# When the int32 weights are copied to bf16 scratch: all at once before attention, or a quarter in each head group

## The edit

The twelve copies are no longer issued in one row behind the first group's weights. They are collected in a list, a quarter of each of the three matrices at a time, and group g issues the three copies of quarter g on the GpSimd queue at the point between its norms and its attention, after a wait for TensorE to have finished the group's projections and norms. The weights of the next group come behind them in the same queue. The number that the feed-forward stages wait for is taken after the last group's copies.

```diff
     d_wg0 = QG.dma(dW0, wuv0_sb[:, :, :],
                    w_uv[:, 0:HG * VD].rearrange("(c p) f -> p c f", p=128))
 
+    cast_pieces = []
     for j in range(4):
-        QG.dma(dD2, g_scr[j * 1408:(j + 1) * 1408, :], wq_gate[j * 1408:(j + 1) * 1408, :])
-    for j in range(4):
-        QG.dma(dD2, u_scr[j * 1408:(j + 1) * 1408, :], wq_up[j * 1408:(j + 1) * 1408, :])
-    for j in range(4):
-        QG.dma(dD2, d_scr[j * 512:(j + 1) * 512, :], wq_down[j * 512:(j + 1) * 512, :])
-    d_d2d = dD2.n
+        cast_pieces.append((g_scr[j * 1408:(j + 1) * 1408, :],
+                            wq_gate[j * 1408:(j + 1) * 1408, :]))
+        cast_pieces.append((u_scr[j * 1408:(j + 1) * 1408, :],
+                            wq_up[j * 1408:(j + 1) * 1408, :]))
+        cast_pieces.append((d_scr[j * 512:(j + 1) * 512, :],
+                            wq_down[j * 512:(j + 1) * 512, :]))
...
         if grp != 0:
             al.free("wuv_sb", "wuk_sb", "wuq_sb")
 
+        QG.wait(tS, tS.n)
+        for dst_p, src_p in cast_pieces[grp * 3:(grp + 1) * 3]:
+            QG.dma(dD2, dst_p, src_p)
+        if grp == NGRP - 1:
+            d_d2d = dD2.n
         QT.wait(dB, dB.n)
```

## The program it belongs to

```python
x = x + _L0_attn_ref(_layernorm(x), w_dq, g_q, w_uq, w_dkv, w_kr, g_kv, w_uk, w_uv, w_o)
x = x + _L0_ffn_ref(_layernorm(x), wq_gate, s_gate, wq_up, s_up, wq_down, s_down)

# attention
q  = rmsnorm(x @ w_dq, g_q) @ w_uq                 # 16 heads of 128 + 64 (rotary)
kv = rmsnorm(x @ w_dkv, g_kv)
k_nope, v = kv @ w_uk, kv @ w_uv
k_pe = apply_rope(x @ w_kr)
out = softmax(causal(q k^T * scale)) v @ w_o

# feed-forward
W    = (wq.astype(float32) - 128.0) * scale[:, None]
y    = qlinear(silu(qlinear(x, wq_gate)) * qlinear(x, wq_up), wq_down)
```

## The kernel as it stood

| what | value |
|---|---|
| median time of two runs | 4069.7 us (4031.8 and 4107.6) |
| the profiled execution's own time | 4018.48 us |
| span of the slowest core in it (core 4) | 4016.5 us |
| PE busy | 2084.0 us (52%) |
| DVE busy / ACT busy | 911.1 us (23%) / 558.9 us (14%) |
| chain that ended last: PE / DVE / another core or an unknown queue / DMA | 45% / 17% / 12% / 10% |
| DMA share, 700 to 1300 us | 1.01 of 16 engines, 113 GB/s |
| PE busy, 700 to 1300 us | 108.6 us |
| DMA share, 1500 to 2450 us | 0.03, 6 GB/s |

### Its profile

How to read it: one execution, slowest core, us unless ns; L and a number is a source line. 1 busy time by engine, 2 the same in 40 slices (tenths; PEclk the granted TensorE clock), 3 DMA queues, 4 the chain that set the end, 5 groups by cost and what they waited for, 6 DMA issues and landing times.

```text
span 4016.5 us, 26794 instructions; the slowest of 8 cores (3985.8 to 4016.5 us)
## 1 busy us (share of the span) xinstructions
PE 2084.0 (52%) x8174; PEld 792.2 (20%) x8330; DVE 911.1 (23%) x1224; ACT 558.9 (14%) x731; POOL 23.9 (1%) x36
## 2 busy tenths in 40 slices
PE   0222212000055475475557547476888888877555
PEld 0111100000021122122112112132333333333222
DVE  5211222000024235244434524131000000100111
ACT  1122122000000240241133034121000001000000
POOL 0000000000000000000000000000000000000000
PEclk9966556555577697698779769787999999998778
DMA  2222244999999200100100000643333323123333
GB/s 34 53 63 63 63 95 92 119 111 110 111 110 112 34 1 3 23 1 2 24 1 1 2 1 1 140 134 82 63 63 61 65 48 72 38 66 84 78 82 79
DMA packets 374105, 239.73 MB, mean 60 GB/s; under 512 B 344596, under 2 KB 355988, under 8 KB 366741
## 3 DMA queue, kind: packets, MB, share of 16 engines
q0 software_dynamic: 17936, 92.01, 18.9%
q1 hardware_dynamic: 356038, 146.00, 15.8%
HBM read 226.03 MB, written 85.98 MB: 78 GB/s over the span
## 4 chain that ended last, share of the span: by engine, by line
PE 45%; DVE 17%; another core or an unknown queue 12%; DMA 10%; ACT 7%; issue 6%; SPq 2%; DVEq 1%; ACTq 0%; POOL 0%; POOLq 0%
PE ps_u__153 L985 4%; PE ps_g__150 L985 4%; PE ps_u__152 L985 4%; PE ps_g__151 L985 4%; DMA xst__34<-x_full 2%; DMA x1r__141<-x_scr 2%; ACT p_sb__73 L799 2%; DVE act_sb__144 L1001 2%; DMA qpe_ext__66<-rpqbf__77 2%; SPq L75 2%; DVE rec_sb__74 L814 1%; DVE p_sb__73 L806 1%; DVE st__37 L335 1%; DMA wo_sb__128<-w_o 1%
## 5 line engine op out<-in xcount | busy, mean ns | idle before, releaser
L472 PE MATMUL ps_c__56<-hwin__38,wdq_sb__55 128*128 128x512 bf16 x30 | 10.7, 534 | 559.9 <-DMA hwin__38<-hst__35 559.9
L387 PE MATMUL ps_c__49<-hwin__38,wdkv_sb__45 128*128 128x512 bf16 x61 | 21.8, 535 | 356.4 <-DMA hwin__38<-hst__35 356.4
L806 DVE TENSOR_TENSOR p_sb__73<-p_sb__73,masks__17 128x512 bf16<-128x512 bf16 x256 | 108.9, 425 | 314.6 <-ACT p_sb__73 L799 311.9
L985 PE MATMUL ps_g__150<-h2T__129,slab__145 128*128 128x512 bf16 x690 | 160.1, 382 | 13.2 <-DMA slab__145<-g_scr 11.4
L985 PE MATMUL ps_u__153<-h2T__129,slab__146 128*128 128x512 bf16 x689 | 157.7, 379 | 4.5 <-issue 1.1
L985 PE MATMUL ps_u__152<-h2T__129,slab__146 128*128 128x512 bf16 x690 | 158.0, 379 | 3.7 <-issue 0.7
L985 PE MATMUL ps_g__151<-h2T__129,slab__145 128*128 128x512 bf16 x689 | 158.0, 379 | 0.7
L1001 DVE SCALAR_TENSOR_TENSOR act_sb__144<-ps_u__152,sup_c__8,gate_sb__147 128x512 bf16<-128x512 f32 x44 | 33.0, 751 | 512.2 <-PE ps_u__152 L985 507.8
L491 DVE RECIPROCAL rrow__43<-rrow__43 1x512 f32<-1x512 f32 x2 | 6.7, 3342 | 506.7 <-ACT rrow__43 L488 506.7
L472 PEld LDWEIGHTS ps_c__56<-hwin__38,wdq_sb__55 128*128 128x128 bf16 x32 | 4.0, 130 | 568.8 <-issue 568.0
L1045 PE MATMUL ps_d__156<-dslab__148,act_sb__144 128*128 128x512 bf16 x91 | 35.9, 394 | 137.5 <-DMA dslab__148<-d_scr 137.5
(11 more groups left out here) (474 smaller groups left out, 3587.9 us busy)
## 6 DMA issues: line engine op xcount, KB each, us to landing
g_scr<-wq_gate POOLq DMA_DIRECT2D x4, 5632.0 KB, 136.4
u_scr<-wq_up POOLq DMA_DIRECT2D x4, 5632.0 KB, 344.0
d_scr<-wq_down POOLq DMA_DIRECT2D x4, 5632.0 KB, 551.0
xst__34<-x_full SPq DMA_DIRECT2D x16, 1024.0 KB, 5.7
xst__34<-x_q SPq DMA_DIRECT2D x8, 1024.0 KB, 5.6
xqst__130<-x_q SPq DMA_DIRECT2D x8, 1024.0 KB, 5.6
wo_sb__128<-w_o POOLq DMA_DIRECT2D x2, 4096.0 KB, 36.1
x_scr<-x1st__131 SPq DMA_DIRECT2D x8, 1024.0 KB, 3.8
```

Source lines behind the costliest of these rows:

```text
L806: dep_v = QV.op(lambda v, pbuf=pbuf, midx=midx: v.tensor_mul(p_sb[:, pbuf:pbuf + 1, :], p_sb[:, pbuf:pbuf + 1, :], masks[:, midx:midx + 1, ...
L985: return t.matmul(pp[:, :], slab[sb_i][:, c:c + 1, hcl * 128:(hcl + 1) * 128], h2T[:, c:c + 1, nt * 512:(nt + 1) * 512], start=(c == 0), s ...
```

## On the chip

Faster: a run takes 9.0% less time than it did.

The changed kernel took 3678.51 us (median of 11 runs) against 4039.62 us (10 runs of the kernel before). The ratio is 0.9102, 95% interval 0.9088 to 0.9117, so 8.8 to 9.1% less; the medians differ by 361 us. The medians are of all runs, the ratio only of those in which neither half of the cores ran at a markedly lower clock. The profiled execution took 3680.99 us; its slowest core is core 0 with a span of 3678.9 us, where before it was core 4. This pair of profiled executions differs by 338 us (4018.48 - 3680.99), 24 us less than the medians do: before, the profiled execution took 21 us less than the median, after, 2 us more.

The account below looks back on a forecast made before the run. Where the change acts, TensorE was taken as bound by data, waiting for transposes slowed by casts. Gain 433 us (421 window, some 12 first group) less 113 gives 320; 4018 - 320 = 3698; predicted 3695 us, range 3640 to 3775.

Parts of the forecast that it names:

- the transposes were the sufferer: Second query window: its fourth transpose, issued at 689.80 just after the casts began, crawls and leaves TensorE idle until 1116.40.
- The reason given for the crawl: Transposes of the second query window crawl because cast copies fill the DMA engines, busy share about 1.0 between 700 and 1300.
- 421 us for the freed window: Second query window: its matmuls start at about 695 instead of 1116.4 once the casts move, saving 421 us.
- 4.3 us were taken for the freed transpose: Second query window: the fourth transpose, freed of the casts, lands like an undisturbed one, in 4.28 us.
- The costs that come back: Losses from casts inside the four groups: weights, output weights and bound rows, together 113 us against a gain of 433.
- 75 for weights: The next group's weights queue behind the casts, so three groups wait about 25 us each.
- 18 for the output weights: Output weights, 45.72 us, start about 18 us later.
- 20 for bound rows: The last bound row of each group meets the first cast: about 5 us in each of four groups.
- the 144 us of attention: Attention of a group, from the end of the bound row's copy at 1699.2 to about 1843, lasts 144 us.
- The fear that casts run at half speed beside busy engines: Beside busy attention, three casts take 320 us; each group loses about 180, time about 4300; chance of slower 0.03.
- 53 to 55 us a piece: Casting copies, read from the median down-projection piece landing after 551.0 us: 157 to 165 us for three.
- 320 us net: Whole kernel: gain of 433 us less 113 us of returning costs, taken from 4018.

## Review

### Why the prediction was right, and which terms were off

The main cause of the outcome: twelve casting copies were issued just before the last transpose of the second query window, and that transpose then took 341.5 to 425.9 us from issue to landing, by core, and TensorE stood idle for 401 to 483 us. The change takes the casts away from it: the transpose lands in 11 to 14 us, and TensorE waits 68 to 73 us for the window. The window's matmuls start 335 to 415 us earlier on the eight cores, 371 us on average, and the slowest core of the profiled pair ends 338 us earlier; the timed runs give a ratio of 0.9102 (0.9088 to 0.9117), 361 us between the medians.

That the transposes were the sufferer was right and is shown by a run: with the casts left in their place but made to wait for the transposes alone, the window started at 706 to 717 us as in the changed kernel. That run also shows that the gain has a second half. It took 3903.83 us (ratio 0.9636), because the casts' 630 us then fall in one piece on the first group, and TensorE waits 214 to 225 us for the second group's weights behind them. With a quarter of the casts in each group, 157 us of them fall beside attention, which needs almost no DMA, and of this wait 11 to 18 us remain before the second group. Whether one uncut row of casts with those weights ahead of it would do as well, no run shows.

The reason given for the crawl, that the casts fill the DMA engines, fell short. With the same bytes cast at the same moment in column slices, the engines were as full (99.5% by the casts' queue) and the same transpose landed in 26.51 us (409.5 on that core before). In the kernel before, the cast packets average 30 KB, and the engines passed 1332 of them beside 1331 transpose packets in 360 us: 83 of each per engine, 4.3 us a pair. The transpose has 2080 packets, 130 per engine, so the 71 to 89 per engine that were still left at 720 us need hundreds of microseconds, however few bytes they hold. With slices of 1.0 KB a packet, 883 transpose packets passed in 11 us, 0.2 us each per engine. The Trainium skill, "DMA: Bandwidth & Descriptors", section "Queues, rings and completion order", says that each DMA engine goes round between the queues that have work, a whole packet at a time. By that rule the trace should show as many packets of one queue as of the other; it does for the whole-row casts, 1331 to 1332.

The spread between cores follows from the same count: after 720 us core 4 still had 1426 transpose packets to pass and core 5 had 1135, 89 and 71 per engine, and they took 396 and 324 us, some 4.5 us a turn on both.

The size of the gain was read from one core. The forecast took 421 us for the freed window from the slowest core; on that core it is 415.4. But its stall was the longest of the eight, and with the stall gone another core ends last. On core 0, the slowest after, the window gains 338.5 us. The step that failed here is the silent one that the core that is slowest before is also the one that counts after. A smaller miss lies in the landing time: 4.3 us were taken for the freed transpose from an undisturbed one, and it took 11.06.

The costs that come back were sized at 113 us (75 for weights, 18 for the output weights, 20 for bound rows); on core 4 they are about 49, on core 0 about 82. On core 4 TensorE waits 13.24, 12.17 and 6.32 us for weights there. Of each, some 4 us are the last reciprocal and evacuation of the group before (3.37 and 0.70 us), which stood on the chain before the change too, so weights cost about 20 us where 75 were forecast. The bound row took 10.00, 7.68, 9.88 and 7.92 us in place of 1.59, 29 us more in sum where 20 were forecast, and the output weights start no later. On core 0 the weights cost about 27 us and the four bound rows, 15.4 to 15.5 us each, some 56. The forecast took about 5 us for a bound row under the casts without a row to show it; the trace before has such rows on other cores, 12.98 to 16.63 us in the first group of core 5. With the first group's rotary copies and small parts of its projections, 16 us faster, core 4's lead falls from 416.2 us at the start of the first group to 384.1 at the end; core 0's falls from 338.5 to 306.9, for there the first group's four bound rows had run under the casts before as well (7.06 to 15.96 us each), which offsets part of the larger cost.

The step that failed among these costs is that they were added up as if they were independent: the forecast gave the casts only the 144 us of attention, and then counted the bound row's delay as a further loss. That delay runs inside the casts' own time. With the casts held back until the bound rows had landed, the wait for the second group's weights rose from between 10.7 and 18.4 us (by core) to between 28.6 and 33.3, and the kernel took 3717.03 us, no less than with the change (ratio 0.9168, 0.9109 to 0.9226). And the wait is one of place in the queue: with the next group's weights issued ahead of the casts it vanished, the bound rows of the first three groups fell to 5.2 to 8.7 us, and the kernel took 3641.32 us (0.8991, 0.8954 to 0.9028).

The mechanism was right, but that the total came so close is partly luck: a gain taken too high for the core that ends last and costs taken too high nearly cancelled. 320 us net were forecast from the profiled 4018 us; the profiled pair differs by 338, and the 3678.51 us lie well inside 3640 to 3775 although two terms were off. The fear that casts run at half speed beside busy engines did not come true: three of them took 157.2 us from issue to landing on the slowest core, and 53 to 55 us a piece had been read from the trace before.

What stays open: why more transpose packets had passed on some cores by the time the casts took over, and why a bound row under the casts takes about 8 to 10 us on four cores and 15 to 16 on the other four.

### What to carry to other kernels

A bulk copy that nobody needs soon should be issued where the next stages need little DMA, in pieces about as long as that stage, and behind the small loads that the following stage waits for. When a small transfer crawls beside a bulk copy, look at bytes per packet of the bulk queue, not only at the busy share of the engines: cutting its contiguous runs can free the small transfer without moving the copy (here 409.5 to 26.51 us for a transpose, 20 to about 9 for a rotary copy). When a forecast rests on the slowest core of one trace, look at the same row on all cores first, since removing the longest stall lets another core end last; and costs that run at the same time as a fixed wait are not added to it.

### What the runs showed of the hardware that was not expected

- The whole-row casts write to HBM in packets of 30 KB on average (39.98 MB in 1332), column slices of a quarter of the gate and up weights in packets of 1.0 KB (20.76 MB in 20502, 800 to 1000 us). The rate depends little on it: 111 GB/s (39.98 MB in 360 us) and 104 GB/s (20.76 MB in 200 us).
- The Trainium skill, "DMA: Bandwidth & Descriptors", section "SWDGE vs HWDGE vs iDMA", gives a packet, the boundary at which an engine changes queues, as preferably no more than 4096 B. The trace counts 30 KB a packet for the whole-row casts; the measurement decides.
- A single row of 2 KB took 15.54 us beside the casts on core 0 of the changed kernel (7.7 to 16.4 by core and group), against 1.59 us alone, nearly as long as the 64 KB rotary copy (20.60 us): the wait hardly goes by the copy's bytes. It does not go by the cast packets' size alone either: with packets of 1.0 KB both took some 8 to 10 us (medians by core).
- While TensorE waited behind the casts, its granted clock was 0.50, the lower of its two levels (1.2 of 2.4 GHz); in the stretch of projections and attention ahead of that wait it was 0.75 (the run with the casts behind the transposes).
